# Later weight loads on the SyncE queue, and three places for the natural tiles of the first pass

**Profiler page.** How to read it: one execution, slowest core, us unless ns; L and a number is a source line. 1 busy time by engine, 2 the same in 40 slices (tenths; PEclk the granted TensorE clock), 3 DMA queues, 4 the chain that set the end, 5 groups by cost and what they waited for, 6 DMA issues and landing times.

```text
span 1236.9 us, 16388 instructions
## 1 busy us (share of the span) xinstructions
PE 1228.1 (99%) x6148; PEld 1027.6 (83%) x6148; DVE 981.3 (79%) x1324; ACT 887.5 (72%) x1467; POOL 86.3 (7%) x76
## 2 busy tenths in 40 slices
PE   8999999999999999999999999999999999999998
PEld 7888888888888888788888788888888888888887
DVE  8998777787777888999999988655547954549888
ACT  6777777877777898888888877655538844458775
POOL 1000100010010222121101101000001000000000
PEclk9999999999999999999999999999999999999999
DMA  9877777778888988999999999676656975768895
GB/s 317 311 286 288 274 272 283 288 275 288 296 295 290 337 306 318 321 368 349 346 344 358 351 343 350 238 253 210 231 199 244 347 259 209 267 243 306 288 386 176
DMA packets 116703, 362.17 MB, mean 293 GB/s; under 512 B 5776, under 2 KB 12688, under 8 KB 116624
## 3 DMA queue, kind: packets, MB, share of 16 engines
q1 hardware_dynamic: 114512, 360.08, 80.4%
q10 hardware_dynamic: 2112, 1.05, 0.3%
HBM read 291.90 MB, written 69.21 MB: 292 GB/s over the span
## 4 chain that ended last, share of the span: by engine, by line
PE 57%; DVE 2%; issue 0%; ACT 0%; DVEq 0%
PE psT L1262 13%; PE psP L1262 13%; PE psQ L1262 7%; PE psT L1264 7%; PE psP L1264 6%; PE psQ L1264 3%; PE psE L1273 1%; DVE lo L996 1%; PE psP L1238 1%; PE psP L1237 1%; PE psP L1236 1%; PE psE L1517 1%; PE psE L1516 1%; PE psT L1237 1%; PE psT L1238 1%; PE psT L1236 1%
## 5 line engine op out<-in xcount | busy, mean ns | idle before, releaser
L1136 DVE TENSOR_TENSOR lo<-raw,hi 128x1024 fp32r<-128x1024 f32 x231 | 276.3, 1221 | 100.9 <-ACT hi L744 100.2
L744 ACT ACTIVATE hi<-raw 128x1024 fp32r<-128x1024 f32 x231 | 241.2, 1058 | 133.1 <-PE psP L1264 72.3
L970 DVE TENSOR_TENSOR lo<-stage,hi 128x1024 fp32r<-128x1024 f32 x128 | 156.5, 1222 | 58.8 <-ACT hi L647 57.8
L1262 PE MATMUL psP<-hi,h_hi 128*128 128x512 f32 x488 | 162.9, 415 | 1.1 <-DVE lo L885 1.0
L885 DVE TENSOR_TENSOR lo<-raw,hi 128x1024 fp32r<-128x1024 f32 x128 | 155.6, 1217 | 2.6 <-ACT hi L605 2.2
L639 ACT ACTIVATE stage<-psT 128x512 f32<-128x512 f32 x256 | 148.7, 587 | 8.1 <-PE psT L1311 5.6
L1262 PE MATMUL psP<-lo,h_hi 128*128 128x512 f32 x488 | 151.6, 392 | 0.0
L1264 PE MATMUL psP<-hi,h_lo 128*128 128x512 f32 x488 | 150.6, 390 | 0.0
L605 ACT ACTIVATE hi<-raw 128x1024 fp32r<-128x1024 f32 x128 | 134.4, 1050 | 10.1 <-PE psP L1238 6.2
L647 ACT ACTIVATE hi<-stage 128x1024 fp32r<-128x1024 f32 x71 | 75.2, 1059 | 89.5 <-PE psQ L1238 89.3
L1311 PE MATMUL psT<-ident,raw 128*128 128x128 f32 x1024 | 133.7, 273 | 0.7 <-ACT stage L639 0.7
(11 more groups left out here) (225 smaller groups left out, 2047.5 us busy)
## 6 DMA issues: line engine op xcount, KB each, us to landing
raw<-adjT_scratch SPq DMA_DIRECT2D x144, 1024.0 KB, 5.3
raw<-in_adj_dram SPq DMA_DIRECT2D x122, 1024.0 KB, 7.4
adjT_scratch<-stage SPq DMA_DIRECT2D x64, 1024.0 KB, 5.4
keep<-in_adj_dram SPq DMA_DIRECT2D x4, 1024.0 KB, 11.6
keep<-adjT_scratch SPq DMA_DIRECT2D x3, 1024.0 KB, 4.9
raw<-in_adj_dram SPq DMA_DIRECT2D x4, 512.0 KB, 5.9
acc<-adjT_scratch SPq DMA_DIRECT2D x1, 1024.0 KB, 7.3
out_dram<-x ACTq DMA_DIRECT2D x4, 256.0 KB, 6.4
```

The lines of the kernel that those rows point to most:

```text
L744: act.activation(hi_at(place2(n)), tile2(n), ACT.Copy).then_inc(a_hi, 1)
L970: dve.tensor_tensor(lo_t, t_dst(q), f32(hi_t), ALU.subtract).then_inc(t_lo, 1)
L1136: dve.tensor_tensor(lo_at(place2(n)), tile2(n), f32(hi_at(place2(n))), ALU.subtract).then_inc(a_lo, 1)
L1262: pe.matmul(dst[:, b, :], wh, m[:, half[b]], start=opens, stop=False)
```

**Old kernel.**

- time, median of 3 runs (lowest to highest): 1238.59 us (1238.19 to 1238.61)
- the profiled execution, its own time: 1239.15 us
- its span in the trace: 1236.9 us
- PE (TensorE matmul) busy: 1228.1 us, 99%
- PEld (TensorE weight load) busy: 1027.6 us, 83%
- DVE (VectorE) busy: 981.3 us, 79%
- ACT (ScalarE) busy: 887.5 us, 72%
- DMA: 362.17 MB, mean 293 GB/s

**Reference program.**

```
deg  = sum of each row of A                    # of A.T for the second term
L0:  x += (A / deg) @ h @ W_in + (A.T / deg_T) @ h @ W_out
L1:  x += (A.T @ h) / sum(A, axis=0)
L2:  x += concat(h, A @ h) @ W
L3:  x += swish(A @ swish(A @ h @ W3 + b) @ W3 + b)
```

**Change tried.** SyncE issues the last megabyte of x after the loads of super row 2, and the weights after those of super row 4, where all of them stood ahead of the first store. Natural tiles take places 0, 1 and 4 in turn (place 4 is the pair hj_hi, hj_lo, which was idle in this pass), and ScalarE and VectorE make them two steps ahead, over the border of a slab too. VectorE's statistics for the third group of x move one operation ahead.

```diff
+        def nat_place(J, q):
+            return (0, 1, 4)[(J * SLOTS + q) % 3]
...
@@ SyncE, slab
                         load_super(J + 1, 0, guard=True)
+                    if first and I == 1:
+                        sp.dma_start(x[:, 2 * WIDE:].rearrange("p (t d) -> p t d", d=P), x_t[:, 2 * TS:, :]).then_inc(x_loaded[3], 16)
+                    if first and I == 3:
+                        for w, src in ((wi, w_in), (wo, w_out), (w2a, w_l2[0:P, :]), (w2b, w_l2[P:2 * P, :]), (w3, w_l3)):
+                            sp.dma_start(w[:, :], src).then_inc(w_in_sem, 16)
+                        sp.dma_start(b3[:, :], b_l3.partition_broadcast(P)).then_inc(w_in_sem, 16)
...
             load_super(0, 1, guard=False)
-            sp.dma_start(x[:, 2 * WIDE:].rearrange("p (t d) -> p t d", d=P), x_t[:, 2 * TS:, :]).then_inc(x_loaded[3], 16)
-            for w, src in ((wi, w_in), (wo, w_out), (w2a, w_l2[0:P, :]), (w2b, w_l2[P:2 * P, :]), (w3, w_l3)):
-                sp.dma_start(w[:, :], src).then_inc(w_in_sem, 16)
-            sp.dma_start(b3[:, :], b_l3.partition_broadcast(P)).then_inc(w_in_sem, 16)
             slab(0, first=True)
...
@@ ScalarE
-                if not (first and q < 2):
-                    act.wait_ge(nat_used, g - 1)
-                act.activation(hi[:, q % 2, :], nat_tile(q), ACT.Copy,
+                if g > 2:
+                    act.wait_ge(nat_used, g - 2)
+                act.activation(hi_at(nat_place(J, q)), nat_tile(q), ACT.Copy,
...
             def slab(J, first=False, last=False):
-                natural_hi(J, 0, first)
                 if first:
+                    natural_hi(J, 0, first)
...
                     act.activation(h_hi[:, P:BANK], pt[:, P:BANK], ACT.Relu).then_inc(hs_hi, 1)
+                    natural_hi(J, 2, first)
...
-                    if q + 1 < SLOTS and not (first and q == 0):
-                        natural_hi(J, q + 1, first)
+                    if q + 2 < SLOTS:
+                        if not (first and q == 0):
+                            natural_hi(J, q + 2, first)
+                    elif not last:
+                        natural_hi(J + 1, q + 2 - SLOTS, False)
...
@@ VectorE
-                dve.tensor_tensor(lo[:, q % 2, :], nat_tile(q), f32(hi[:, q % 2, :]), ALU.subtract).then_inc(nat_lo, 1)
+                place = nat_place(J, q)
+                dve.tensor_tensor(lo_at(place), nat_tile(q), f32(hi_at(place)), ALU.subtract).then_inc(nat_lo, 1)
...
-                natural_lo(J, 0)
                 if first:
+                    natural_lo(J, 0)
...
-                    if q + 1 < SLOTS and not (first and q < 3):
-                        natural_lo(J, q + 1)
+                    if q + 2 < SLOTS:
+                        if not (first and q == 0):
+                            natural_lo(J, q + 2)
+                    elif not last:
+                        natural_lo(J + 1, q + 2 - SLOTS)
...
                         split_h(1, pt[:, BANK:2 * BANK], LN0 + 1, True)
-
-                        natural_lo(J, 3)
-                    if first and I == 0 and u >= 2:
-                        first_step(2, (1, 3)[u - 2])
+                    if first and I == 0 and u >= 1:
+                        first_step(2, (0, 1, 3)[u - 1])
...
-                    if first and q == 1:
-                        first_step(2, 0)
...
@@ TensorE
-                        tile_product(q, q % 2, q == 0, q == SLOTS - 1,
+                        tile_product(q, nat_place(J, q), q == 0, q == SLOTS - 1,
                                      None if first else J).then_inc(nat_used, 1)
```

**After the run.** The kernel needs nearly the same time, 0.29% less.

The kernel now takes 1235.05 us (median of 8 runs, 1234.49 to 1236.56), where the kernel before took 1238.60 us (8 runs): 3.55 us less. The ratio is 0.9971, with a 95% interval of 0.9962 to 0.9981.

The account below looks back on a forecast made before the run. TensorE was taken to bound the kernel, with most to win in the first slab; 1.7 + 1.2 + 0.3 - 0.2 = 3.0 us of gain gave 1235.5 us, range 1232.8 to 1238.3.

Parts of the forecast that it names:

- 118.30 us for a later slab: First pass: a later slab's 32 steps, 3.70 us each, small row products included; slab 0 loses 2.4 us against it.
- The open waits at the start: Slab 0, step 4: VectorE's natural lo (1.00 us) and ScalarE's copy behind the late store (about 0.7) cost TensorE 1.7 us.
- The hidden lateness in slab 0: Mid slab 0: natural lo made just in time makes TensorE late by tenths; one more step of lead gains 1.2 us.
- VectorE's own work stays: Slab 0: VectorE, busy 37.43 of 40 us, keeps its work despite the lead; part of the 1.2 us count.
- Later slabs: The first pass's slabs after slab 0 have little to win, 0.3 us together.
- ScalarE's copy at the start: At the start, ScalarE's copy comes about 0.2 us later, behind the third natural tile; taken off the gain.
- The other side: ScalarE's in-order wait for row loads costs some 0.2 us in each of 31 super rows; slower by over 0.2%: 0.05.
- Later passes: Passes after the first, bound by TensorE, pass the first pass's gain on; sum 3.0 us.

**Why the prediction was right, and where its terms were off.**

The main cause of the measured gain is that two waits which followed each other at the start of slab 0 went together (2.12 us), and that natural tiles made one step earlier no longer sit at the end of VectorE's queue when TensorE asks for them (1.49 us over the rest of slab 0). In the traces, product 1 to 127 of the first pass (its natural products, counted from 0 over the four slabs of 32) takes 468.00 us where it took 472.18, 4.18 us less: these two and 0.57 in the three later slabs. Product 1 itself started 0.45 us later in the profile after. The forecast was 1235.5 us, a gain of about 3.0; measured were 1235.05 us and 3.55.

That the time came within half a us owes something to luck: all three gains came out larger than forecast, 4.18 us for 3.2, and in the profile the later start of product 1 took 0.45 of that back, for another reason than the 0.2 us that the prediction had taken off. The prediction set slab 0 against 118.30 us for a later slab, which is the length of the stretch that was read; from product 32 to product 64 it is 118.11 us, so slab 0 lost about 2.6 us against it and not 2.4. No term hangs on that. The terms:

- *The open waits at the start, 1.7 us.* Right in kind, low in size: 2.12 us up to product 5. The step from product 3 to 4, with the wait for the natural lo, fell from 4.87 to 3.63 us, 1.24 less; the prediction took it at the 1.00 us that the profile lists as idle. The step from product 4 to 5, with the late store, fell from 4.33 to 3.61, 0.72 less where 0.7 was forecast, and product 3 follows product 2 0.16 us sooner, which was not forecast. The two prices may be added only because both waits went. With the SyncE part alone (x and weights behind later loads) this stretch gained 0.71 us and the kernel took 1238.28 us, where the kernel before took 1238.64. With the places and the lead alone it gained 0.31 us and the kernel took 1236.55 us, because TensorE, early at product 4, then waited 1.49 us for ScalarE, which waited 2.16 us for the store. Over product 1 to 127 the halves gain 0.71 and 2.23 us, 2.94 in sum, and the whole 4.18; the whole times say the same (0.36 and 2.09 us for the halves, 3.55 for the whole). How much is missing is not settled: the kernel before and two that differ from it only in VectorE's order behind product 5 took 15.39 to 16.25 us for this stretch, as the first store landed at one time or another.
- *The hidden lateness in slab 0, 1.2 us.* Right in mechanism, low in size: 1.49 us. It sits in six steps, the first of super rows 2 to 7, that took 3.87 or 3.88 us and take 3.62 to 3.64 now. In the kernel before, the natural lo ended only 0.14 us before the product that needs it (39.09 and 39.23 for product 8); in the kernel after it ends 2.75 us before. The lead alone brings the gain (1.40 us), the DMA order alone does not (96.30 us for this stretch, where it was 96.29). That it is the order of VectorE's queue was shown without any lead: with one copy of 0.68 us moved from ahead of the natural lo to behind it, in the kernel before, the same six steps fell to 3.63 or 3.64 us and the stretch gained 1.45 us. The Trainium skill, in "TensorE: Matmul & The Clock Gate", section "Architectural detail: the array is 16× 32×32, not 1× 128×128", calls the queues of ScalarE and VectorE strictly first in, first out; the traces agree: VectorE's operations come in program order, and the copy that nobody needs yet holds up the one behind it by 0.60 us (35.53 to 36.13).
- *"VectorE's own work stays"*, which kept that term small. In the stretch from 30 to 118 us of the kernel after VectorE is busy 82.29 of 88.00 us, 94%. It kept up with 3.65 us a step all the same, and the six steps came down to the length of their neighbours.
- *Later slabs, 0.3 us.* Measured 0.57, of it 0.45 in the last slab (product 96 to 127: 117.49 before, 117.04 after), where VectorE has added work again; the lead alone brings 0.52 of it.
- *ScalarE's copy at the start, 0.2 us later.* This step failed. In the profile after, the third natural tile is rounded ahead of that copy, and the copy still waits 0.46 us for TensorE's transposes; in the kernel with the lead alone it waits 0.33 us. The tile went into idle time and cost nothing. Product 1 was later in the profile after because the first transposes started at 10.50, not 10.06. They need the last load of the first super row, which is issued at 2.7 us in both kernels and landed 7.7 us later where it had landed after 7.3. All that is issued ahead of it is the same in both, so this is no work of the change; over six profiles product 1 starts between 12.17 and 12.90, in no order by kernel.
- *The other side: row loads that come too late for the longer lead, 1242 us.* It did not come about. The loads land 7.2 to 11.2 us after issue, median 9.0; past the start, ScalarE waits for one only once in the whole first pass, for 0.37 us, and TensorE's next steps are as long as in the slab before. ScalarE does ask about 9 us after the issue, as forecast (issued at 35.85 and 36.41, first rounded at 45.52), and that was enough.

Later passes handed the gain on, as forecast: 3.73 us at product 127, 3.8 us in the span.

**What to carry to other kernels.**

Where two waits stand one behind the other on the bounding engine, their prices add up only if both go. The later one can be taken away alone for its full price (0.71 us here); the earlier one alone brought next to nothing up to product 5, as the engine came sooner to the later wait and stood there longer. So half of such a change, tried alone, can show far less than its share. An engine at 94% that runs in order can hold up a busier one through a single operation that stands in the wrong place; look at which steps are longer than their neighbours, not at the share. Before a tile is given one more place, try whether an operation that is needed later can go behind the tile's: here that brought 1.45 us in the same stretch without any place, though the operation moved behind cost 0.42 us at the border of the slab, and the kernel as a whole took 1238.91 us against 1239.36, no clear gain.

**What the runs showed of the hardware.**

Issuing a transfer can hold up the issuing queue for long. In the profile before, the first weight (64 KB) took SyncE 7.68 us to issue, behind six megabytes of adj and x issued in the 9 us before it; in the profile after, issued at 52.08 us, it took 1.13 us, and the five small transfers behind it about 0.5 us each:

```profile
9.90 7.68 SPq L451 DMA_DIRECT2D wi<-in_L_gnn_W_in_dram  x1
```

```profile
52.08 1.13 SPq L434 DMA_DIRECT2D wi<-in_L_gnn_W_in_dram  x1
53.26 0.54 SPq L434 DMA_DIRECT2D wo<-in_L_gnn_W_out_dram  x1
```

The first line is of the kernel before, the others of the kernel after. The likely reason is the number of transfers still under way at that time; no run here changed it alone. It was the issuing, and not the landing of the weights, that made the first store late: it went at 20.98, right behind the issue of the last small transfer (20.50, 0.43 us), which landed only 3.2 us after its own issue.

A gap between matmuls is hidden in TensorE's busy time up to some tenths of a us: the six long steps, 0.24 us longer than their neighbours, show as busy throughout. Single matmuls of 128x512 are listed with 0.39 us and start 0.23 us apart, so each overlaps the next. The Trainium skill, in "Perfetto Trace Analysis", section "Tensor Engine Instruction (MATMUL, LD_WEIGHTS)", says that the end of a TensorE instruction in the profile is an estimate. The overlap fits this, but no run here shows it.
